# A tower of three cross layers behind an embedding gather: block 1's rows written by another queue, its loads placed before the last pair of x0rep tiles

### Which function is being tuned?

```python
e = jnp.stack([tbl_f[ids[:, f]] for f in range(39)], axis=1)      # (512, 39, 16), float32
x0 = xk = e
for idx, (W, b) in enumerate([(w0, b0), (w1, b1), (w2, b2)]):      # W: (39, 39 or 64, 128)
    z = jnp.einsum('bhd,bkd,hks->bsd', x0, xk, W) + b[None, :, None]
    z = jax.nn.relu(z)
    if idx != 2:
        xk = z[:, :64, :]
        direct.append(z[:, 64:, :])
    else:
        direct.append(z)
z = jnp.sum(jnp.concatenate(direct, axis=1), axis=-1)             # (512, 256)
h = jnp.concatenate([z, dense_ctx], axis=1)                        # (512, 272)
h = jnp.maximum(h @ W_top1 + b_top1, 0.0)
h = jnp.maximum(h @ W_top2 + b_top2, 0.0)
return h @ W_top3                                                  # (512, 1)
```

### What does the change do?

The x0 rows of block 1 are written to DRAM by ScalarE's queue right behind those of block 0, under a semaphore of their own, and no longer by SyncE's queue behind the x0rep loads. SyncE loads x0a and the first two x0b tiles of block 1 before x0rep tiles 16 and 17, and the next two x0b tiles behind those. ScalarE first makes the high part of block 0's x0, then copies x0a, and only then copies x0t and writes it; the low part is subtracted by VectorE from the PSUM bank and not from x0t. To let that be, the transposes and the selected rows stand in other banks, and TensorE selects the third group of layer 0 behind the first one's contraction, the last two before the third one's.

```diff
--- before.py
+++ after.py
@@ -319,6 +319,7 @@
         s_gather = sem("rows_gathered")
         s_turned = sem("transposes_done")
         s_x0t = sem("x0t_copied")
+        s_dram_first = sem("first_x0_written")
         s_dram = sem("x0_written")
         s_x0a = sem("x0a_loaded")
         s_x0b = [sem(f"x0b{i}_loaded") for i in range(B_RING)]
@@ -351,10 +352,8 @@
         assert H1 // P == 4 and H2 // P == 2
 
 
-
         assert GROUPS[0] == [(0, 1), (2, 3), (4, 5), (6,)]
-        CHOSEN_AT = [1, 2, 0, 1, 0]
-        SELECT_BEFORE = {0: [2], 2: [3, 4]}
+        CHOSEN_AT = [0, 1, 0, 1, 0]
 
         def is_selected(run, n):
             return run.prologue and n < len(CHOSEN_AT)
@@ -371,7 +370,7 @@
 
         def first_turns():
 
-            banks = iter([spare[0], z[2][:, 0:BANK], z[1][:, 0:BANK], z[1][:, BANK:2 * BANK]])
+            banks = iter([z[2][:, 0:BANK], z[2][:, BANK:2 * BANK], spare[0], spare[1]])
             for i in range(2):
                 for d in range(0, D, BANK // BB):
                     yield i, slice(d, d + BANK // BB), next(banks)
@@ -488,19 +487,21 @@
 
 
             sp.wait_ge(s_wsum, 1)
-            sp.wait_ge(s_dram, 2 * 16)
+            sp.wait_ge(s_dram_first, 2 * 16)
             run = Run(prologue)
             for g in GROUPS[1]:
+                if g == GROUPS[1][-1]:
+                    sp.wait_ge(s_dram, 2 * 16)
+                    sp.wait_ge(s_prod, run.products(run.find(0, 0)[-1]))
+                    load_x0a(1)
+                    for t in (0, 1):
+                        load_x0b(1, t)
                 if g[0] == KEPT_T:
                     sp.wait_ge(s_wlow, N_LOW)
-                    write_block(0, 1, 4)
-                    sp.wait_ge(s_dram, 4 * 16)
-                    for t in range(B_RING):
-                        load_x0b(1, t)
-                    sp.wait_ge(s_prod, run.products(run.find(0, 0)[-1]))
-                    load_x0a(1)
                 for t in g:
                     load_x0rep(0, t)
+            for t in range(2, B_RING):
+                load_x0b(1, t)
             rest_of_x0b(1, run, 1)
 
             def one_half(run, i, turned):
@@ -512,7 +513,7 @@
                         load_x0rep(b + 1, t)
                 if turned is not None:
                     write_x0(turned, (turned + 1) * (D // 4))
-                    sp.wait_ge(s_dram, (turned + 1) * 64)
+                    sp.wait_ge(s_dram, turned * 64 + 32)
 
             with nc.Fori(0, BT - 1, engines=[mybir.EngineType.SP], hint_back_edge=True) as bt:
                 run = Run(body, bt)
@@ -605,22 +606,31 @@
             act.activation(dense_t, spare[1][0:DENSE, 0:B], ACT.Copy).then_inc(s_dense_copied, 1)
 
             act.wait_ge(s_zero, 4)
-            for r, (i, dims, bank) in enumerate(first_turns()):
+            turns = list(enumerate(first_turns()))
+
+            def copy_turns(n):
+                for r, (i, dims, bank) in turns[n:n + CH]:
+                    act.wait_ge(s_turned, r + 1)
+                    act.activation(x0t[:, i, dims, :], bank[0:F, :].rearrange("p (d b) -> p d b", b=BB), ACT.Copy
+                                   ).then_inc(s_x0t, 1)
+
+            def write_rows(i, done):
+                act.wait_ge(s_x0t, CH * (i + 1))
+                for twice in (1, 0):
+                    act.dma_start(block_rows(i)[twice * F:(twice + 1) * F, :], x0t[:, i].rearrange("p d b -> p (d b)")
+                                  ).then_inc(done, 16)
+
+            for c, (r, (i, dims, bank)) in enumerate(turns[0:CH]):
                 act.wait_ge(s_turned, r + 1)
-                act.activation(x0t[:, i, dims, :], bank[0:F, :].rearrange("p (d b) -> p d b", b=BB), ACT.Copy
-                               ).then_inc(s_x0t, 1)
-                if i == 0:
-                    act.activation(x0_cut[0:F, r * BANK:(r + 1) * BANK], bank[0:F, :], ACT.Copy).then_inc(s_x0high, 1)
-
-            act.wait_ge(s_x0t, 2)
-            for twice in (1, 0):
-                act.dma_start(block_rows(0)[twice * F:(twice + 1) * F, :], x0t[:, 0].rearrange("p d b -> p (d b)")
-                              ).then_inc(s_dram, 16)
-
+                act.activation(x0_cut[0:F, c * BANK:(c + 1) * BANK], bank[0:F, :], ACT.Copy).then_inc(s_x0high, 1)
             for c in range(CH):
                 act.wait_ge(s_chosen, c + 1)
                 act.activation(x0a[0:F * SH_PER, c * BANK:(c + 1) * BANK],
                                z[0][0:F * SH_PER, c * BANK:(c + 1) * BANK], ACT.Copy).then_inc(s_x0first, 1)
+            copy_turns(0)
+            write_rows(0, s_dram_first)
+            copy_turns(CH)
+            write_rows(1, s_dram)
 
             act.wait_ge(s_wraw, 16 * N_WRAW)
             for l, t in tiles_of("split"):
@@ -703,7 +713,7 @@
                         r = turn_at[n - COPY_LAG]
                         before = run.body_no + 1
                         if r == 0:
-                            act.wait_ge(s_dram, before * 64)
+                            act.wait_ge(s_dram, before * 64 - 32)
                         copy_x0t(r, before * (D // 4))
 
             def mlp_part(part, n, banks):
@@ -795,10 +805,9 @@
             for c in range(CH):
                 cols = slice(c * BANK, (c + 1) * BANK)
                 dve.wait_ge(s_x0high, c + 1)
-                dve.wait_ge(s_x0t, c + 1)
-                dve.tensor_tensor(x0_cut[LO_ROWS:LO_ROWS + F, cols],
-                                  x0t[:, 0].rearrange("p d b -> p (d b)")[:, cols],
-                                  x0_cut[0:F, cols].bitcast(F32), ALU.subtract).then_inc(s_x0cut, 1)
+                bank = list(first_turns())[c][2]
+                dve.tensor_tensor(x0_cut[LO_ROWS:LO_ROWS + F, cols], bank[0:F, :], x0_cut[0:F, cols].bitcast(F32),
+                                  ALU.subtract).then_inc(s_x0cut, 1)
 
             def low_weights():
 
@@ -940,6 +949,7 @@
 
             pe.wait_ge(s_gather, 16 * (F - N_S))
             pe.wait_ge(s_found, N_S)
+            pe.wait_ge(s_dense_copied, 1)
             for i, dims, bank in first_turns():
                 rows = slice(i * BB, (i + 1) * BB)
                 for j, d in enumerate(range(D)[dims]):
@@ -966,13 +976,11 @@
                 mm.then_inc(s_chosen, 1)
 
             pe.wait_ge(s_selectors, 2)
-            pe.wait_ge(s_x0t, 2)
-            pe.wait_ge(s_dense_copied, 1)
             select_first()
             select_group(0)
+            pe.wait_ge(s_x0t, CH)
             select_group(1)
             pe.wait_ge(s_x0first, CH)
-            pe.wait_ge(s_x0t, 4)
             pe.wait_ge(s_wsum, 1)
 
             def contract(l, weights, data, start, stop, banks=range(CH)):
@@ -1045,10 +1053,14 @@
                         pe.wait_ge(s_x0t, run.body_no * (D // 4) + (D // 4 + r - 1))
                     if not is_split(g):
                         pe.wait_ge(s_prod, run.products(n))
-                    if run.prologue and n in SELECT_BEFORE:
-                        for m in SELECT_BEFORE[n]:
-                            select_group(m)
+                    if run.prologue and n == 2:
+                        pe.wait_ge(s_x0t, 2 * CH)
+                        select_group(3)
+                        select_group(4)
                     complete(run, n) if g.tiles == GROUPS[l][-1] else add(run, n)
+                    if run.prologue and n == 0:
+                        pe.wait_ge(s_prod, run.products(1))
+                        select_group(2)
                     if n in turn_at:
                         turn(turn_at[n])
 
```

### What did one profiled run look like?

How to read it: one execution, slowest core, us unless ns; L and a number is a source line. 1 busy time by engine, 2 the same in 40 slices (tenths; PEclk the granted TensorE clock), 3 DMA queues, 4 the chain that set the end, 5 groups by cost and what they waited for, 6 DMA issues and landing times.

```text
span 716.9 us, 6518 instructions
## 1 busy us (share of the span) xinstructions
PE 668.0 (93%) x1955; PEld 356.7 (50%) x1955; DVE 602.1 (84%) x346; ACT 206.5 (29%) x234; POOL 217.1 (30%) x143
## 2 busy tenths in 40 slices
PE   3498919999999999999999999999999999899997
PEld 3353514555555454555455545655455545454455
DVE  8766827998899998998899889989999989697581
ACT  1033202432342224422242224332422234214221
POOL 7578830008888500048788200000000000000000
PEclk9868968999999999999999999999999999999999
DMA  6689873997389936995599639974799269910000
GB/s 207 177 192 237 212 176 104 239 239 209 102 193 228 234 120 169 236 224 155 132 233 239 176 98 235 235 210 122 173 231 255 99 146 233 237 43 0 1 0 1
DMA packets 50500, 120.97 MB, mean 169 GB/s; under 512 B 11346, under 2 KB 22956, under 8 KB 50373
## 3 DMA queue, kind: packets, MB, share of 16 engines
q1 hardware_dynamic: 43055, 116.20, 65.4%
q0 software_dynamic: 4320, 1.11, 1.6%
q10 hardware_dynamic: 3108, 3.45, 1.6%
HBM read 118.17 MB, written 4.91 MB: 172 GB/s over the span
## 4 chain that ended last, share of the span: by engine, by line
PE 82%; DMA 6%; SPq 4%; POOL 3%; issue 2%; DVE 2%; ACT 1%; DVEq 0%; ACTq 0%
PE banks L982 77%; DMA x_dram<-turned 3%; SPq L460 3%; POOL emb L558 3%; DMA x0a<-x_dram 2%; DVE prod L887 1%; PE banks L1065 1%; PE banks L1059 1%; PE banks L938 1%; PE banks L1058 1%; DVE low L843 1%; DMA emb<-in_tbl_dram,ids_sb 1%; SPq L453 0%; PE banks L1061 0%; DMA ids_sb<-in_ids_dram 0%
## 5 line engine op out<-in xcount | busy, mean ns | idle before, releaser
L982 PE MATMUL banks<-prod,w_whole 128*128 128x512 f32 (+1 forms) x1056 | 473.5, 600 | 6.7 <-DVE prod L887 6.7
L887 DVE TENSOR_TENSOR prod<-x0rep,xk 128x2048 f32<-128x2048 f32 (+1 forms) x161 | 359.8, 2272 | 34.6 <-ACT xk L656 20.0
L982 PEld LDWEIGHTS banks<-prod,w_whole 128*128 128x128 f32 (+1 forms) x1056 | 202.7, 193 | 236.3 <-issue 229.3
L558 POOL DMA_INDIRECT emb<-in_tbl_dram,ids_sb x135 | 216.1, 1601 | 181.9 <-PE banks L938 130.3
L692 ACT ACTIVATE high<-prod 128x2048 fp32r<-128x2048 f32 x48 | 91.7, 1910 | 217.9 <-DVE prod L887 132.2
L843 DVE TENSOR_TENSOR low<-prod,high 128x2048 fp32r<-128x2048 f32 x48 | 109.8, 2287 | 30.4 <-ACT high L692 30.4
L982 PE MATMUL banks<-high,w_high 128*128 128x512 f32 x192 | 77.1, 483 | 0.0
L656 ACT ACTIVATE xk<-banks,bias 64x512 f32<-64x512 f32 x64 | 43.6, 682 | 114.0 <-PE banks L982 113.5
L887 DVE TENSOR_TENSOR prod<-x0b,x0a 117x2048 f32<-117x2048 f32 (+1 forms) x28 | 56.5, 2020 | 17.4 <-DMA x0a<-x_dram 14.9
L982 PE MATMUL banks<-low,w_high 128*128 128x512 f32 x192 | 52.3, 395 | 14.6 <-DVE low L843 14.6
L982 PE MATMUL banks<-high,w_low 128*128 128x512 f32 x192 | 59.6, 392 | 0.0
(11 more groups left out here) (73 smaller groups left out, 178.0 us busy)
## 6 DMA issues: line engine op xcount, KB each, us to landing
x0rep<-x_dram SPq DMA_DIRECT2D x312, 256.0 KB, 10.0
x0b<-x_dram SPq DMA_DIRECT2D x49, 468.0 KB
x0a<-x_dram SPq DMA_DIRECT2D x7, 468.0 KB
x_dram<-turned SPq DMA_DIRECT2D x14, 156.0 KB
emb<-in_tbl_dram,ids_sb POOLq DMA_INDIRECT x135
w_whole<-in_L_rec_w_dram SPq DMA_DIRECT2D x4, 256.0 KB, 3.7
x0rep<-in_L_rec_w_dram SPq DMA_DIRECT2D x6, 128.0 KB, 3.6
w_cols<-in_L_rec_w_dram ACTq DMA_DIRECT2D x1, 760.5 KB
```

What stands on the lines that cost most here:

```text
L558: pool.indirect_dma_start(emb[:, f, :], None, tables[f], bass.IndirectOffsetOnAxis(ap=column(f), axis=0)).then_inc(s_gather, 16)
L887: dve.tensor_tensor(dst, in0, in1, ALU.mult).then_inc(s_prod, 1)
L982: mm = pe.matmul(z[l][:, cols], weights, data[:, cols], start=start, stop=stop)
```

### How long did it take before?

| | before |
|---|---|
| median of 3 runs | 720.17 us (717.29 to 721.48) |
| the profiled execution, its time | 719.02 us |
| its span | 716.9 us |
| mean granted TensorE clock | 0.968 |
| TensorE busy | 668.0 us, 93% |
| VectorE busy | 602.1 us, 84% |
| ScalarE busy | 206.5 us, 29% |
| GpSimd busy | 217.1 us, 30% |
| DMA | 120.97 MB, mean 169 GB/s |

### Faster or slower?

Faster: a run takes 1.1% less time than it did.

The changed kernel takes 710.77 us (710.5 to 711.81, 4 runs) where the kernel before, beside it, takes 718.98 us (717.29 to 721.48, 4 runs): the ratio is 0.9886, with a 95% interval of 0.9851 to 0.9921, 8.2 us or 1.1% faster. The profiled execution took 710.54 us with a span of 708.3 us, 8.6 us less than before.

The account below looks back on a forecast made before the run. It took a chain of transfers to bound the kernel where the change acts, then TensorE almost alone. The earlier landing gave 720.2 - 7.7 = 712.5 us, range 708.5 to 717; clock and late-tile terms stayed outside the sum.

Parts of the forecast that it names:

- The write and the order of the loads: Before block 1's first layer-0 product: the write leaves SyncE's queue, and three loads, not five, stand ahead of the product.
- that term: Block 1's load landing: stream drained near 85 us, three loads of 3.1 us, landing near 94.5 us, 7.7 us earlier than 102.2.
- The start is not even: Layer-0 start: taken as even, earlier products against a later third selection; x0rep stream begins near 43 instead of 40.74 us.
- falls into the gap: Layer 1's last products: the later x0rep stream delays them, but that falls into TensorE's gap before block 1's layer-0 work.
- The clock: Behind TensorE's gap before block 1's layer-0 work: a shorter gap may leave its clock less low, 1 to 2 us gained.
- The late x0b tiles: Block 1's layer 0: x0b tiles 2 to 5 come later, 4 and 5 near 111 us; may give back 1 to 2 us.
- The rival: Late x0b tiles make TensorE wait 5 us again, later stream costs 5 us in layer 1: 722 us; chance of slower 0.05.

### Why was the prediction right in its number, and where its sum was wrong?

The prediction gave 712.5 us, 7.7 us less than before, and the kernel took 710.77 us, 8.2 us less than the 718.98 us beside it. The main cause of the outcome is the one that it named: block 1's x0a and x0b land earlier, so that TensorE's idle time before the first layer-0 work of block 1 fell from 14.57 to 5.60 us and that work starts at 101.17 instead of 106.81 us. But this is worth 5.4 us, not 7.7. Another 3.1 us came from a place that the prediction didn't look at, and the sum of the two, 8.6 us of span, fell near the forecast by chance.

**The write and the order of the loads.** The step said that the write leaves the queue and that three loads and not five stand ahead of the product. Both parts are real. With the write alone moved to ScalarE's queue the kernel took 714.7 us and x0a landed 3.0 us earlier; with the order of the loads alone changed it took 713.9 us and the product started 4.2 us earlier; the kernel before took 719.0 us beside them. The write's share is the pause behind it: 54 GB/s from 84 to 88 us before, 209 GB/s with the write alone moved, 226 GB/s after.

**The size of that term was wrong.** The prediction had the x0rep stream start near 43 us (it did: 43.44 us), drain near 85 us, then three loads of 3.1 us, with a landing at 94.5 us. x0b landed at 96.6 us. VectorE waited for x0rep until 89.12 us, so the stream ended about 4 us later than reckoned; the three loads behind it took 7.5 us, 2.5 us each (96.62 - 89.12 = 7.5), not 3.1 us. The 3.1 us had come from the stretch of 17.3 us between SyncE's first issue behind the write and x0a's landing. A fifth of it is 3.5 us and not 3.1, and more than five loads were in it: it opened with the pause (0 GB/s until 86.5 us), and from 86.5 to 102.3 us 220 GB/s moved 3.5 MB, where five loads of 468 KB are 2.4 MB; the rest is the four x0rep loads issued behind x0a. (The write stood behind 35 loads of x0rep, not 36, which changes nothing.) The two errors point in opposite directions and leave 2.1 us.

**The start is not even.** The prediction took the new order of the start as costing nothing beyond a stream that begins some 2 us later. With the same write and the same order of loads but the old start, x0b landed at 91.9 us, TensorE idled 1.66 us, and the body of the program ran 7.3 us earlier than in the changed kernel: 4.7 us of that are the earlier landing, and the other 2.6 us go with the clock, which the changed kernel has granted at 0.54 for the 6 us behind its gap (6 x 0.46 = 2.8 us). So in these traces the changed start (the new order of ScalarE's copies with its banks and selections) takes back more than half of the 12.7 us that the body had gained. The times of these two kernels, 709.5 and 710.8 us, don't tell them apart, as the first also keeps the long stall told of below. With the write, the loads and the split from the bank as in the changed kernel and the old start alone put back, the kernel took 703.2 us, ratio 0.9798 (0.975 to 0.9846), against 710.8 us, ratio 0.9886 (0.9851 to 0.9921): that is the price of the start, 7.5 us. The prediction's argument that a later stream "falls into the gap" holds for TensorE's work in layer 1; for x0b, at the end of the same stream, it counted some 2 us of delay where 4.7 us were measured, and for the rest of the start nothing.

**The clock.** The prediction had the clock give back 1 to 2 us behind a shorter gap. It gave nothing: behind 14.57 us of idle time and behind 5.60 us alike the first four matmuls took 2.07 us, at half clock (1.2 GHz, granted 0.53 to 0.54 over the next 6 us). Only behind a gap of 1.66 us did they take 1.19 us, at the full 2.4 GHz.

**The late x0b tiles.** Tiles 2 to 5 of x0b, now loaded behind x0rep 16 and 17, were to cost 1 to 2 us. VectorE did wait for them, 1.84 and 1.56 us, but TensorE ran from 103.04 us through 50 matmuls without a gap. The rival, that this costs 5 us and makes the kernel slower, didn't come about.

**What was missed: a stall at the exit of the loop.** VectorE stands there for 5.62 us before and 3.69 us after, on nothing that the profile names. In the traces of all eight kernels run here it stands before the same instruction by count, number 665 of VectorE's records from 0. The change takes two waits out of VectorE's program, which moves the stall behind one more product. VectorE resumes at about the same point in both, 10.0 and 10.3 us behind the same copy of ScalarE (618.34 - 608.35 and 613.18 - 602.92), but after the change it has one product more done by then; TensorE has something to work on, and its idle time falls from 3.20 to 0.45 us plus 0.35 us later. Before, the clock was also granted at half for 3.4 us from 620.3 us on; after, it wasn't. With those two waits taken out and the loads left alone, the stall was 3.73 us in the new place and the kernel took 716.3 us, ratio 0.9959 (0.9932 to 0.9987). With two idle waits put back into the changed kernel, the stall was 5.55 us in the old place. So the place and the length of the stall follow the count of instructions: that is shown. That it is the fetch of instructions is inferred: in all eight traces one 8 KB packet of an instruction queue starts inside the stall, and VectorE resumes 2.2 us behind that start (before, 616.1 and 618.34 us; after, 610.9 and 613.18 us), whether the stall is the long or the short one. The other transfers are loads of x0rep and weights, at 237 GB/s. No run moved the packet by itself, so the fetch stays the likeliest cause and not a shown one. The DMA queues of the kernel before from 612.8 to 618.3 us (packets, MB, share of 16 engines):

```profile
q1 hardware_dynamic: 395, 1.29, 103.1%
q14 instruction: 1, 0.01, 0.6%
```

The Trainium skill, page "Runtime: NRT & Kernel Launch", section "Instruction fetch mechanics", says that instructions are streamed in blocks through a queue of the engine's own, and that a taken branch to outside the window held forces a fetch first. A place that keeps its count agrees with the blocks; the branch does not fix it, as the stall ends 24 records behind the loop's last branch before and 26 after, some 45 us later. In medians the effect is less sharp than in the traces, 1.6 us for the added waits, where single runs of that kernel spread from 709.3 to 716.0 us, and 6.2 us between the two kernels with the old start. In part that is another clock loss: three of the five traces with the long stall (with the loads' order alone, with both edits and the old start, and with the two waits added) have 3.4 us more of half clock some 15 us before the end, and VectorE waits 8.5 us there instead of 6.8; none of the three with the short stall has it. Whether the stall brings it about is open.

**What cost nothing.** ScalarE's first evacuation of layer 0 waits 15.27 us, at the end for a bias load, and starts at 61.16 instead of 57.47 us, as the new write and the later copies delay the small loads behind them. TensorE's later work in layer 1 still ends ahead of x0b's landing, so this 3.7 us sits in front of a gap that is there anyway.

### What carries over to other kernels?

A write that SyncE issues and then waits for behind a long run of loads costs twice: its turn in the queue, and a pause in which nothing is queued behind it; issue it from another queue, early, and look at what that queue then delays. When you estimate a landing, take one load's time from a stretch without a pause in it, and count the start of the stream as a full term: here a stream begun 2.9 us later, behind a changed start, had x0b landed 4.7 us later. After a change that touches an engine's program anywhere, compare the same instruction late in both traces: a constant difference that jumps at one point shows a second cause, here a stall behind a loop's exit that two instructions fewer had moved.

### What did the runs show of the hardware that was not expected?

A wait on no named cause can hang on the count of an engine's instructions: two waits more or fewer, some 570 us earlier, moved a stall of 5.4 to 5.6 us to another product, where it was 3.7 us long, and 3.1 us at the loop's exit with it. And a gap of TensorE of 5.6 us cost as much clock as one of 14.6 us (2.07 us for the four matmuls behind either), while one of 1.7 us cost none (1.19 us).
